# One GpSimd power behind each scatter of the sequence stage, in a fused state-space and mixture-of-experts layer

## The chip, the cores and the metric

The kernel runs on one core of a Trainium2 chip. The metric is device time of one execution in microseconds; before the change its median over three runs is 333.84 us (332.75 to 333.99).

## What is computed

A sequence layer with layernorm behind it, then a routed expert layer with layernorm behind it. The input is 2048 tokens of 128 features, all in float32.

```python
proj = x @ W_in.T                       # xp, z, B, C, dt for 16 heads of 8, state 16
dt = softplus(dt_low @ dt_W.T + dt_b)
# chunked scan over the sequence in chunks of 64: inside a chunk (y_intra)
# and from the carried state (y_cross); then D_param, rms norm, silu gate
x = layernorm(x + y @ W_out.T)

logits = -dist2(x, keys) + x @ rw.T + rb          # 16 experts
topv, topi = top_k(logits, 4)
w = softmax(topv)
hidden = gelu(x @ w1[e].T + b1[e])                # 512 hidden features
exp_out = hidden @ w2[e].T + b2[e]
x = layernorm(x + sum over the 4 chosen e of w * exp_out)
```

## The kernel before

All five engines have their instruction streams written by hand, each a function under one block; what orders them is waits on semaphores and, within an engine, the order of its stream. There are three stages.

The sequence stage goes over 16 tiles of 128 tokens, two to a pair, eight pairs. TensorE projects, scores and carries the state, VectorE and ScalarE take the products out of PSUM and scale them, and per pair VectorE ends with the router: the four best experts, and for each token and choice a slot, a row number in the table `xrows` in HBM, in which each expert has 2048 rows. `slots` (lines 1009 to 1016) writes these numbers to `sli` and raises `sli_dve`. GpSimd's `send(m_)` (lines 1495 to 1503) waits for a pair's four results and then issues eight indirect DMAs, one for each of two tiles and four choices: each scatters the 128 rows of a tile (140 floats each: the features, expert numbers, ids and gates) into `xrows`. Each of them raises one of the semaphores `sent`.

Between the stages VectorE builds a table of blocks out of the experts' counts (lines 1119 to 1165) and raises `tab_done`. SyncE waits for that table and then, at line 403, for all 16 scatters of each choice, before it reads the first block of rows back from `xrows` (`rows_in`, lines 405 to 420).

The expert stage goes over 72 blocks of rows, each of one expert or of two halves: TensorE turns the rows (line 691), multiplies by the first weights (707), ScalarE applies gelu, TensorE multiplies by the second weights (729), and GpSimd's `give` scatters the weighted results to `yrows` (1518). The last stage reads the four results of every token back, adds them to the token and normalizes.

GpSimd's stream is thus, in order: four copies that reorder the transposed input (line 1507), the eight calls of `send`, the 72 scatters of `give`. `ones` is a 128 by 128 tile that VectorE sets to 1.0 at line 1029, as the third of the memsets that raise `set_dve`.

Of the kernel before, what the change touches and what calls it, by code (L numbers as in the profile page):

```python
# [17 lines left out]
ALU = mybir.AluOpType  # L18
# [7 lines left out]
P = 128  # L26
D = 128
S = 2048
NT = S // P
# [5 lines left out]
E, TOPK, F = 16, 4, 512  # L35
# [63 lines left out]
def run_steps(eng, body, n, unroll, lo, last, top=None):  # L99


    hi = lo + (n - lo) // unroll * unroll
    for s in range(lo):
        if top and s % unroll == 0:
            top(Step(0, unroll, s, True))
        body(Step(0, unroll, s, True))
    with eng.Fori(lo // unroll, hi // unroll) as i:
        if top:
            top(Step(i, unroll, 0, False))
        for u in range(unroll):  # L110
            body(Step(i, unroll, u, False))
    for s in range(hi, last):
        if top and s % unroll == 0:
            top(Step(0, unroll, s, True))
        body(Step(0, unroll, s, True))


def wait_apart(eng, waits, past, past_value):


    waits = [(sem, v if isinstance(v, int) else eng.to_reg(v)) for sem, v in waits]
    eng.wait_ge(past, past_value)
    for sem, v in waits:
        eng.wait_ge(sem, v)
# [50 lines left out]
def block_and_moe(nc, d, debug=None):  # L175
    at, _ = const_table()
    with ExitStack() as ctx:
        def sb(name, shape, dt=F32):
            return ctx.enter_context(nc.sbuf_tensor(name, shape, dt))

        def sem(name):
            return ctx.enter_context(nc.semaphore(name))
# [12 lines left out]
        ones, chunk = sb("ones", [P, P]), sb("chunk", [P, 2, P])  # L195
# [76 lines left out]
        rp, g1, g2, pen = (sb(n, [P, NBP]) for n in ("rp", "g1", "g2", "pen"))  # L272


        warm = sb("warm", [P, 1])
        RB = 4
        used[0] = 0
        xb = [view(ROW) for i in range(RB)]
# [44 lines left out]
        def chunk_totals(g, k):  # L323
# [11 lines left out]
        ksq_done, ksq_mm, kb_done, wo_done0, set_dve, ones_dve, bf_done = (  # L335
            sem(n) for n in "ksq_done ksq_mm kb_done wo_done0 set_dve ones_dve bf_done".split())
# [36 lines left out]
        def expert_at(engine, k):  # L373
            _, regs = nc.values_load_multi_w_load_instructions(
                tbi[0:1, 0, bass.ds(k, 1)], engines=[engine], min_val=0,
                max_val=E - 1, skip_runtime_bounds_check_because="the table holds counts cut to E - 1")
            return regs[0]
# [62 lines left out]
        def _(pe):  # L440
# [50 lines left out]
            def key_squares(_):  # L491
                pe.wait_ge(ksq_done, 1)
                pe.wait_ge(fE_act, 1)
                pe.wait_ge(fC_act, 1)
                mm(bank[5][:, 16:16 + E], ones[:, :], ksq[:, :], start=True, stop=True).then_inc(ksq_mm, 1)
# [267 lines left out]
        def _(ve):  # L763
# [9 lines left out]
            def skip_weights(_):  # L773
                ve.wait_ge(ld["win"], 16)
                tt(wxd[:].rearrange("p (h w) -> p h w", h=H), winT[:, 0:D].rearrange("p (h w) -> p h w", h=H),
                   sm("D_param").unsqueeze(2).broadcast_to([P, H, HD]), ALU.mult).then_inc(wxd_done, 1)
# [716 lines left out]
        @block.gpsimd  # L1493
        def _(po):
            def send(m_):
                if m_ == 0:
                    po.wait_ge(zero_out, 16)
                for done in ("x2_dve", "pk_dve", "gate_dve", "sli_dve"):
                    po.wait_ge(s1[done], m_ + 1)
                for g in (2 * m_, 2 * m_ + 1):  # L1500
                    for k in range(TOPK):
                        po.indirect_dma_start(out=xrows, out_offset=bass.IndirectOffsetOnAxis(ap=sli[:, g, k:k + 1], axis=0),  # L1502
                                              in_=rows_all[:, g, :], in_offset=None).then_inc(sent[k], 16)

            for g in range(4):
                po.wait_ge(ld[f"xT{g}"], 16)
                po.tensor_copy(xTp[:, 4 * g:4 * g + 4, :].rearrange("d (m q) (s i) -> d m q s i", m=2, s=2),
                               xT_all[:, g * 4 * P:(g + 1) * 4 * P].rearrange("d (m s q i) -> d m q s i", m=2, s=2, q=NC)
                               ).then_inc(xTp_pool, 1)

            for m_ in range(NP):
                send(m_)


            def give(b):
                r = b.slot(RB)
                wait_apart(po, [(s3["yw_act"], b.count()), (s3["id_dve"], b.count())], zero_out, 16)
                po.indirect_dma_start(out=yrows, out_offset=bass.IndirectOffsetOnAxis(ap=idi[r][:, 0:1], axis=0),  # L1518
                                      in_=yw[r][:, :], in_offset=None, bounds_check=S * TOPK - 1,
                                      oob_is_err=False).then_inc(put[r], 16)  # L1520

            run_steps(po, give, NF, 4, LO3, NBLK)
# [40 lines left out]
```

## Time and profile before

| | before |
|---|---|
| median of three runs | 333.84 us |
| the profiled execution | 331.73 us |
| its span, first to last instruction | 329.9 us |
| TensorE, VectorE, ScalarE busy | 86%, 62%, 64% |
| GpSimd busy | 42%, 139.6 us |
| the 64 scatters of the sequence stage | 62.1 us busy |
| mean granted clock of TensorE | 0.936 |

Times in the profile count from the start of the span. Busy time is counted engine by engine; idle time ahead of an instruction is given with what ended it ("issue": nothing that the profile shows). A chain of waits is followed back from the last instruction, at each step to what released it.

### The profile page before, as it was taken

What the parts mean: (1) busy time and instruction counts of PE and PEld (TensorE: products, weight loads), DVE (VectorE), ACT (ScalarE), POOL (GpSimd) and SP (SyncE); (2) the same over time, 40 slices, a digit from 0 to 9 for tenths busy, and PEclk for the clock granted to TensorE, in tenths of its full rate; (3) what the DMA queues carried; (4) which work ended last, traced back from release to release, by engine and by line L of the source; (5) the groups of instructions that cost most, each with busy time, mean ns of one, the idle gap of its engine ahead of it and who ended that gap; (6) DMA issues with size and microseconds to landing.
All of it is one profiled execution on the core that took longest, in us unless ns stands there. A gap on an engine that the chain in (4) does not pass through costs nothing.

```text
span 329.9 us, 10872 instructions
## 1 busy us (share of the span) xinstructions
PE 284.0 (86%) x2945; PEld 253.3 (77%) x2946; DVE 204.8 (62%) x896; ACT 210.2 (64%) x728; POOL 139.6 (42%) x144
## 2 busy tenths in 40 slices
PE   2999999999999874213999999999999999997592
PEld 2986787887787753103999999999999999996471
DVE  2149688988988964674465655655665656652172
ACT  1494666656666522200888888888888888987065
POOL 1100003575575575670264654545544655434000
PEclk9999999999999975555999999999999999999899
DMA  7999900111111111111222222222222222200694
GB/s 229 269 350 348 445 12 17 55 56 45 47 56 35 55 55 39 50 61 43 54 70 76 67 67 78 67 66 81 66 68 79 68 68 69 49 18 9 209 337 92
DMA packets 25250, 33.18 MB, mean 101 GB/s; under 512 B 4299, under 2 KB 18020, under 8 KB 24832
## 3 DMA queue, kind: packets, MB, share of 16 engines
q1 hardware_dynamic: 20432, 23.29, 23.4%
q0 software_dynamic: 4352, 8.79, 7.8%
q10 hardware_dynamic: 432, 0.67, 0.7%
q8 instruction: 18, 0.29, 0.4%
q14 instruction: 16, 0.13, 0.1%
HBM read 21.76 MB, written 11.50 MB: 101 GB/s over the span
## 4 chain that ended last, share of the span: by engine, by line
PE 78%; DVE 7%; DMA 5%; issue 4%; ACT 3%; POOL 2%; SPq 1%; POOLq 0%; ACTq 0%; DVEq 0%
PE bank L707 18%; PE bank L729 17%; PE bank L702 4%; PE bank L526 4%; PE bank L512 4%; PE bank L503 4%; PE bank L691 3%; PE bank L755 3%; PE bank L719 3%; PE bank L551 2%; PE bank L564 2%; POOL xrows L1502 2%; PE bank L487 2%; PE bank L574 2%; PE bank L603 2%
## 5 line engine op out<-in xcount | busy, mean ns | idle before, releaser
L1518 POOL DMA_INDIRECT yrows<-shared,idi x72 | 75.0, 1041 | 82.0 <-ACT shared L1459 62.3
L1502 POOL DMA_INDIRECT xrows<-rows_all,sli x64 | 62.1, 970 | 77.1 <-DVE sli L1016 60.1
L1438 ACT ACTIVATE shared<-bank,shared 128x128 f32<-128x128 f32 x256 | 73.2, 369 | 20.5 <-PE bank L707 20.5
L707 PE MATMUL bank<-shared 128*128 128x128 f32 x512 | 69.2, 279 | 0.0
L729 PE MATMUL bank<-w2s,shared 128*128 x512 | 67.7, 275 | 0.0
L707 PEld LDWEIGHTS bank<-shared 128*128 128x128 f32 x512 | 63.8, 196 | 0.0
L729 PEld LDWEIGHTS bank<-w2s,shared 128*128 128x128 f32 x512 | 62.3, 192 | 0.0
L1204 DVE COPY shared<-w1s 128x644 f32 x64 | 32.8, 513 | 32.0 <-issue 31.2
L1423 ACT ACTIVATE shared<-bank 128x128 f32<-128x128 f32 x72 | 21.2, 294 | 16.7 <-PE bank L691 16.7
L1459 ACT ACTIVATE shared<-shared,idg 128x128 f32<-128x128 f32 x72 | 30.1, 420 | 1.4 <-DVE shared L1215 1.4
L691 PE MATMUL bank<-cst,shared 128*128 128x128 f32 x72 | 20.4, 284 | 8.2 <-DMA shared<-xrows 8.2
L1308 ACT ACTIVATE shared<-bank,small 128x256 f32<-128x256 f32 x64 | 25.0, 477 | 0.0
L876 DVE TENSOR_TENSOR shared<-bank,small 128x512 f32<-128x512 f32 x32 | 21.3, 683 | 0.2 <-issue 0.2
L1218 DVE TENSOR_TENSOR shared<-bank,shared 128x128 f32<-128x128 f32 x64 | 18.4, 287 | 3.4 <-PE bank L729 2.7
L1183 DVE TENSOR_REDUCE idg<-sel 128x2 f32<-128x8 f32 x72 | 11.6, 161 | 13.7 <-ACT shared L1459 10.6
L691 PEld LDWEIGHTS bank<-cst,shared 128*128 128x128 f32 x72 | 10.4, 145 | 10.3 <-issue 9.5
L1176 DVE SCALAR_TENSOR_TENSOR sel<-shared,tb 128x8 f32<-128x8 f32 x64 | 14.0, 219 | 6.9 <-issue 4.0
L512 PEld LDWEIGHTS bank<-xT_all,winT 128*128 128x128 f32 x128 | 16.1, 192 | 2.4 <-issue 0.5
L526 PE MATMUL bank<-shared 64*64 64x256 f32 x256 | 17.5, 389 | 0.2 <-issue 0.2
L512 PE MATMUL bank<-xT_all,winT 128*128 128x128 f32 x128 | 17.0, 276 | 0.0
L1434 ACT ACTIVATE shared<-bank,shared 128x64 f32<-128x64 f32 x64 | 14.0, 330 | 2.4 <-PE bank L702 2.4
L702 PEld LDWEIGHTS bank<-shared 128*128 128x128 f32 x128 | 15.2, 194 | 0.2 <-issue 0.2
(195 smaller groups left out, 481.1 us busy)
## 6 DMA issues: line engine op xcount, KB each, us to landing
shared<-xrows SPq DMA_DIRECT2D x64, 70.0 KB
w1s<-in_w1T SPq DMA_DIRECT2D x1, 4128.0 KB, 25.2
w2s<-in_w2T SPq DMA_DIRECT2D x1, 4096.0 KB, 23.4
w1s<-yrows SPq DMA_DIRECT2D x8, 512.0 KB, 7.8
yrows<-shared,idi POOLq DMA_INDIRECT x72
xrows<-zrow SPq DMA_DIRECT2D x1, 1120.0 KB, 14.1
xp_all<-in_xp SPq DMA_DIRECT2D x1, 1024.0 KB, 7.7
w1s<-in_b SPq DMA_DIRECT2D x1, 1024.0 KB, 21.7
```

Source lines behind the costliest of these rows:

```text
L512: m = mm(bank[2][:, k * P:(k + 1) * P], winT[:, c0:c0 + P], xT_all[:, t * P:(t + 1) * P], start=True, stop=True)
L526: m = mm(bank[3 + r][q * Q:(q + 1) * Q, j * 256:(j + 1) * 256], c_[half, 2 + j, q * Q:(q + 1) * Q], cbd[t % 2][half, j, q, :], start=True, ...
L691: pe.transpose(bank[0][:, 0:P], xb[b.slot(RB)][:, 0:D], ident).then_inc(s3["bt_mm"], 1)
L702: m = mm(bank[1 + u][:, f * P + h * HB:f * P + (h + 1) * HB], wh[:, f * P:(f + 1) * P], xbT[u][:, h * HB:(h + 1) * HB], start=True, stop=T ...
L707: m = mm(bank[1 + u][:, f * P:(f + 1) * P], w[:, f * P:(f + 1) * P], xbT[u][:, :], start=True, stop=True)
L729: m = mm(bank[5 + u][:, 0:D], hT[u][:, f * P:(f + 1) * P], w2s[:, bass.ds(ex, 1), f, :], start=(f == 0), stop=(f == FB - 1))
L1204: ve.tensor_copy(w1c[r][:], w1s[:, bass.ds(expert_of(mybir.EngineType.DVE, b), 1), :].rearrange("p o f -> p (o f)")).then_inc(s3["w1_dve"], 1)
L1308: m = act(cbd[t % 2][:, :, :, h * Q:(h + 1) * Q], bank[2][:, 0:2 * P].rearrange("p (j q i) -> p j q i", j=2, q=NC), cp, scale=sm("head4")[ ...
L1438: m = act(hT[u][:, f * P:(f + 1) * P], bank[1 + u][:, f * P:(f + 1) * P], ACT.Gelu, bias=w[:, F + f:F + f + 1])
L1459: act(yw[r][:], yb[u][:], cp, scale=idg[r][:, 1:2]).then_inc(s3["yw_act"], 1)
L1502: po.indirect_dma_start(out=xrows, out_offset=bass.IndirectOffsetOnAxis(ap=sli[:, g, k:k + 1], axis=0), in_=rows_all[:, g, :], in_offset=N ...
L1518: po.indirect_dma_start(out=yrows, out_offset=bass.IndirectOffsetOnAxis(ap=idi[r][:, 0:1], axis=0), in_=yw[r][:, :], in_offset=None, bound ...
```

## The change

Behind each scatter GpSimd raises a column of ones to the power of a column of ones and writes the result to a column of its own in a new scratch tile, `spacer`, that nothing reads. One wait is new, ahead of the first scatter, so that `ones` is written before it is read.

```diff
-        warm = sb("warm", [P, 1])
+        warm, spacer = sb("warm", [P, 1]), sb("spacer", [P, NT * TOPK])
...
                     for k in range(TOPK):
                         po.indirect_dma_start(out=xrows, out_offset=bass.IndirectOffsetOnAxis(ap=sli[:, g, k:k + 1], axis=0),
                                               in_=rows_all[:, g, :], in_offset=None).then_inc(sent[k], 16)
+                        i = g * TOPK + k
+                        po.tensor_tensor(spacer[:, i:i + 1], ones[:, 0:1], ones[:, 0:1], ALU.pow)
...
+            po.wait_ge(set_dve, 3)
             for m_ in range(NP):
                 send(m_)
```

## Rows read from the trace of the kernel before

**Rows 1.** Chain of waits from 138 us, columns start and length in us, what

```profile
138.01 0.18 DVE sli L1016
...
138.26 0.73 issue
138.99 0.96 POOL xrows L1502
...
147.86 2.30 DMA xrows<-rows_all,sli
...
154.27 0.47 PE bank L691
```

**Rows 2.** SyncE's own waits: total us, times, longest us

```profile
SPq L403 <- DMA xrows<-rows_all,sli: 119.5, 2, 118.3
```

**Rows 3.** GpSimd in order of time: start, length, instruction, idle before and releaser

```profile
0.25 0.10 POOL L1557 MEMSET const-float32-1.0<- 128x1 f32 x1
0.28 0.11 POOL L1557 MEMSET const-bfloat16-1.0<- 128x1 bf16 x1
...
7.87 1.73 POOL L1507 COPY xTp<-xT_all 128x512 f32<-128x512 f32 x3 [2.15 <-DMA xT_all<-in_xT]
53.53 1.13 POOL L1502 DMA_INDIRECT xrows<-rows_all,sli  x1 [43.93 <-DVE sli L1016]
54.96 0.96 POOL L1502 DMA_INDIRECT xrows<-rows_all,sli  x1 [0.30 <-issue]
...
65.90 0.96 POOL L1502 DMA_INDIRECT xrows<-rows_all,sli  x1 [2.26 <-DVE sli L1016]
...
78.27 0.95 POOL L1502 DMA_INDIRECT xrows<-rows_all,sli  x1 [2.57 <-DVE sli L1016]
...
90.93 0.95 POOL L1502 DMA_INDIRECT xrows<-rows_all,sli  x1 [2.87 <-DVE sli L1016]
...
103.20 0.96 POOL L1502 DMA_INDIRECT xrows<-rows_all,sli  x1 [2.26 <-DVE sli L1016]
...
115.47 0.96 POOL L1502 DMA_INDIRECT xrows<-rows_all,sli  x1 [2.26 <-DVE sli L1016]
...
127.88 0.95 POOL L1502 DMA_INDIRECT xrows<-rows_all,sli  x1 [2.58 <-DVE sli L1016]
...
138.99 0.96 POOL L1502 DMA_INDIRECT xrows<-rows_all,sli  x1 [1.32 <-DVE sli L1016]
```

**Rows 4.** Groups of instructions, GpSimd: busy us, mean ns, idle before and its releasers

```profile
L1502 POOL DMA_INDIRECT xrows<-rows_all,sli x64 | 62.1, 970 | 77.1 <-DVE sli L1016 60.1 <-issue 17.1
L1507 POOL COPY xTp<-xT_all 128x512 f32<-128x512 f32 x4 | 2.3, 616 | 6.8 <-DMA xT_all<-in_xT 6.8
```

**Rows 5.** Windows: busy us of each engine, then TensorE's clock, DMA share, GB/s

```profile
40.90:53.30 12.40, 12.39 (x179) 9.68 (x179) 10.79 (x48) 7.94 (x26) 0.00 (x0) 1.00 0.04 13
78.10:90.70 12.60, 12.38 (x180) 9.62 (x178) 11.13 (x49) 7.81 (x26) 7.66 (x8) 1.00 0.15 48
140.00:150.00 10.00, 1.44 (x2) 0.50 (x2) 6.95 (x37) 0.00 (x0) 6.74 (x7) 0.50 0.16 57
```

**Rows 6.** Groups of VectorE: first two from 26 to 53 us, rest from 53 to 140

```profile
L943 DVE TENSOR_SCALAR rows_all<-res,mv,rv 128x128 f32<-128x128 f32 x2 | 0.6, 344 | 0.4 <-ACT rv L1354 0.4
L994 DVE CAST rows_all<-i 128x8 f32<-128x8 uint32 x1 | 0.2, 163 | 0.0
...
L869 DVE TENSOR_TENSOR hs<-st,gm 128x128 f32<-128x128 f32 x21 | 5.8, 277 | 0.0
L943 DVE TENSOR_SCALAR rows_all<-res,mv,rv 128x128 f32<-128x128 f32 x14 | 4.6, 368 | 1.2 <-ACT rv L1354 0.3
L994 DVE CAST rows_all<-i 128x8 f32<-128x8 uint32 x7 | 1.4, 205 | 0.0
```

**Rows 7.** VectorE in order of time: a first memset, and the end of the table

```profile
1.10 0.17 DVE L1029 MEMSET ones<- 128x128 f32 x1
...
146.76 0.20 DVE L1153 CAST tbi<-rowat 128x80 int32<-128x80 f32 x1
```

## The prediction

> **What bounds the kernel now.** I read the chain of waits first, at the handover from the sequence stage to the expert stage, because the change touches only the scatters that lie there [rows 1]. The reader should see that from 138 to 154 us nothing but the last pair's eight scatters carries the time: VectorE's slot numbers are ready at 138.19, GpSimd starts the first scatter at 138.99 and the last at 147.86, that one lands 2.30 later at 150.16, SyncE's wait for the scatters ends there, and TensorE's first transpose of the expert stage follows at 154.27. SyncE's own waits say the same: it stood 118.3 us of its time at that line for the scatters and for nothing else [rows 2]. VectorE has what else this stretch needs, the block table, done at 146.96 [rows 7], before they land. So in this stretch a microsecond more on GpSimd between 138 and 148 is a microsecond more of kernel.
>
> Second, GpSimd's own order of time [rows 3]. Seven bursts start about 12.4 us apart, the eighth 11.1 after the seventh. Within a burst a scatter follows the one before after 0.30 us of idle. From the group of all 64 [rows 4] a scatter takes 0.970, and the 56 that are not first in a burst waited 17.1/56 = 0.305, so scatters stand 1.275 apart. The idle time ahead of bursts two to eight is 2.26, 2.57, 2.87, 2.26, 2.26, 2.58 and 1.32. That is what GpSimd has to spare.
>
> Third, the windows [rows 5]: with no scatter in them 12.4 us of the sequence stage hold 10.79 us of VectorE and 12.39 of TensorE; with eight scatters in them 12.6 us hold 11.13 and 12.38. The stage's pace comes from those two engines, and the scatters don't slow it.
>
> **The change part by part.** Removed: nothing. Moved: nothing; the order of each queue stays. Added: a wait on three of VectorE's first memsets, the last of which starts at 1.10 [rows 7]; behind it on GpSimd stand the scatters and who waits for them, but the first of those starts at 53.53, so it costs nothing. A scratch of 64 columns: nothing. And 64 powers, one behind each scatter, on the only engine that carries the chain at the handover. Nobody waits for a power by a semaphore, but the next scatter stands behind it on the same engine, and the last power has nothing of weight behind it: the expert stage's first scatter needs that stage's results, later than 154.
>
> Let e be what one power adds from one scatter's start to the next's. Seven powers lie between the eight scatters of the last burst, so at least 7e comes on the end. More comes when an earlier burst runs into the next. The spare idle of a gap is its length less the 0.30 that a scatter behind another has anyway: 1.96, 2.27, 2.57, 1.96, 1.96, 2.28 and 1.02, together 14.0. Counted back from the last scatter, its delay is the largest of 7e, 15e - 1.0, 23e - 3.3, 31e - 5.3, and so on to 63e - 14.0 (63 powers lie ahead of the last scatter, and all seven gaps are used up). The first term decides up to e = 0.13, the whole sum from about 0.3.
>
> The trace of before has no power, so e is bounded by other rows of GpSimd. From below: the one-column memsets start 0.03 apart [rows 3], which gives 7 x 0.03 = 0.2. Below nothing is excluded: the power is one more instruction on that engine, and what it could relieve is priced below. From above: another scatter, the longest kind that it shows here, 1.275, which gives 63 x 1.275 - 14.0 = 66.3. Between lies the 512-column copy, 0.616 long [rows 4]; three in a row take 1.73 [rows 3], so they start (1.73 - 0.616)/2 = 0.56 apart, and I take this. A power of one column has one element to a lane, which speaks for the memset; but a power is many steps of arithmetic and reads two operands where a memset reads none. It is nearest to the copy, which also reads a tile and writes one, in many steps, and makes no descriptors as the scatter does. The 0.30 idle ahead of a scatter could hide part of the power, if it is time in which the instruction is only being issued; but a scatter that had to wait starts 0.73 after its wait ends [rows 1], so in a burst most of that is hidden already beside the scatter before, and I hide nothing more.
>
> Sum: 63 x 0.56 = 35.3, less 14.0 of idle, gives 21.3 us. The last scatter then starts at about 169.2 in place of 147.86. The reading of rows, the experts and the end come after that unchanged: TensorE's clock is at 0.50, 1.2 GHz, in 140 to 150 already [rows 5], so a longer pause finds nothing more to lose there. The profiled execution of 331.73 (span 329.9) would be 353.0; the runs' median stands 2.1 above it, and 333.84 + 21.3 is 355.1.
>
> A rule of the Trainium skill would price e otherwise. GPSIMD Engine Reference, section Performance versus the Vector engine, gives 4497 ns for a two-operand add of 2048 columns, so by that an estimate for a column is next to nothing beyond the dispatch; it is for an add, and no run here shows it for a power. By that the time would be the first rival's.
>
> **The rivals.**
> First, not slower: the power is short and fits. The mechanism is that burst and powers stay inside the idle of the gaps, and the last burst alone pays. For it speaks the memset row, and the 0.30 that may cover it. At e = 0.10 it is 7 x 0.10 = 0.7, at 334.5; at the memset's spacing 334.0. It decides up to e = 0.18, where 15e - 1.0 is 1.7 us, half a per cent. Against it: the memset computes nothing.
>
> Second, the power is longer than any instruction that GpSimd shows here, the partitions or their steps taken in turn. Then all 63 stand on the path: at twice a scatter's spacing, 2.55, 63 x 2.55 - 14.0 = 147, at 481. No row shows such an instruction, and none excludes it.
>
> Third, VectorE is held up as well. VectorE's scaling of the carried state reads two operands from SBUF, as others of the pair do [rows 6]. If each of a pair's eight powers held up one such instruction for its whole 0.56, that is 4.5 us a pair, against 12.6 - 11.1 = 1.5 of VectorE's idle [rows 5]: the pair would take 15.6 in place of 12.6, over GpSimd's own 8 x 1.835 = 14.7. Over seven pairs the 0.9 between them is 6 us more, 361. Against it: the scatters beside VectorE cost that instruction nothing, 277 ns in the mean. The Trainium skill, SBUF — State Buffer, section Who interferes with whom, says a VectorE instruction with two SBUF inputs contends with a GpSimd instruction that reads SBUF, and that the later one is blocked until the other is through. No run here shows it yet.
>
> Fourth, a gain: the scatters' writing slows VectorE, and spacing them gives that back. The rows of VectorE before the first scatter and beside them differ by 344 to 368 ns for the normalising and 163 to 205 for the packing of ids [rows 6], so 2 x 0.024 + 0.042 = 0.09 a pair, 0.6 in seven, and only if e is under 0.05. That is 333.2 and less than can be told from nothing.
>
> **How the numbers follow.** GpSimd becomes the bound, e between 0.18 and 1.275: 0.55, with its value 355.1 and its own range of 335.5 to 400. Fits: 0.20. Longer than any row: 0.17. VectorE held up: 0.05. Gain: 0.03. A measurement here can tell about half a per cent, 1.7 us, from no change. Slower by more than that is 0.55 + 0.17 + 0.05 = 0.77, less 0.02 for powers at its edge: 0.75; within it 0.22; faster 0.03. The range starts where nothing changes, 332.8 by the lowest of the runs shown, and takes in the other end of the bounds, 400, and the near part of the second rival, to e = 1.5 (63 x 1.5 - 14.0 = 80.5, 414.3). What is left out is the rest of that rival and of the gain, under 2 in 10.
>
> **What would show it.** In GpSimd's order of time after the change: the spacing of two scatters of a burst is 1.275 + e, and this alone decides between forecast and first two rivals. If the forecast holds, no burst after the first begins with a wait for slot numbers, the last scatter starts near 169 and the expert stage keeps its length of about 180 us from the last landing to the end (329.9 - 150.2). If the first rival holds, gaps ahead of the bursts remain. If the third does, VectorE's two-operand instructions become longer and the pairs of the sequence stage take over 14.7. What would make the prediction wrong is a size, e, more than a path: 0.1 us in it is 6.3 us of the time.

## The result, and the profile after

The kernel with the powers takes 354.08 us in the median of ten runs (353.13 to 355.26), the one before 333.33 on the same chips (331.75 to 334.79): 20.75 us more. The means of the runs stand in a ratio of 1.0628, with a 95% interval of 1.0603 to 1.0654. The forecast was 355.1, from 21.3 us more. The profiled execution has a span of 352.3 us in place of 329.9.

The page's groups of GpSimd after the change (busy us, mean ns of one, idle before and what ended it) answer to [rows 4]:

```profile
L1502 POOL DMA_INDIRECT xrows<-rows_all,sli x64 | 66.7, 1042 | 56.6 <-DVE sli L1016 45.1 <-issue 11.3 <-DVE rows_all L1024 0.2
L1505 POOL TENSOR_TENSOR spacer<-ones 128x1 f32<-128x1 f32 x64 | 36.9, 577 | 2.1
```

A power is 0.577 us long, the scatter has grown from 0.970 to 1.042, and the idle ahead of a scatter that ends by "issue" has shrunk from 17.1/56 = 0.305 to 11.3/61 = 0.185. GpSimd's order of time answers to [rows 3]: first the start of the sequence of scatters, then a stretch around 150 us, the first scatter of the last burst at 157.44, then the end.

```profile
54.45 1.13 POOL L1502 DMA_INDIRECT xrows<-rows_all,sli  x1 [44.92 <-DVE sli L1016]
55.69 0.59 POOL L1505 TENSOR_TENSOR spacer<-ones 128x1 f32<-128x1 f32 x1
56.46 1.04 POOL L1502 DMA_INDIRECT xrows<-rows_all,sli  x1 [0.18 <-issue]
...
149.10 0.57 POOL L1505 TENSOR_TENSOR spacer<-ones 128x1 f32<-128x1 f32 x1
149.79 0.50 DVE L1204 COPY shared<-w1s 128x644 f32 x1 [0.74 <-DVE pm L1164]
149.85 1.34 POOL L1502 DMA_INDIRECT xrows<-rows_all,sli  x1 [0.18 <-issue]
...
157.44 1.04 POOL L1502 DMA_INDIRECT xrows<-rows_all,sli  x1 [0.18 <-issue]
...
168.36 1.04 POOL L1502 DMA_INDIRECT xrows<-rows_all,sli  x1 [0.18 <-issue]
169.43 0.57 POOL L1505 TENSOR_TENSOR spacer<-ones 128x1 f32<-128x1 f32 x1
170.19 1.03 POOL L1502 DMA_INDIRECT xrows<-rows_all,sli  x1 [0.19 <-issue]
```

The last two scatters stand 170.19 - 168.36 = 1.83 apart, where they stood about 1.26 apart before. Over all 63 distances it is (170.19 - 54.45)/63 = 1.837. The idle of one to three microseconds ahead of each burst, which [rows 3] shows seven times, is gone: each burst after the first begins with 0.18 of idle that ends by "issue", and only the first scatter of all waits for slot numbers, with its 44.92. (The group's line names VectorE for two more scatters, but these stand inside bursts and have the usual 0.18 to 0.19.) GpSimd runs from 54 to 171 us without a longer pause and is behind VectorE by then. The chain from 170 us (start, length, what) answers to [rows 1]:

```profile
170.19 2.37 DMA xrows<-rows_all,sli
...
172.57 0.03 SPq L403
...
176.60 0.48 PE bank L691
```

The same steps, 22.3 us later, and within 0.1 of the same lengths. From the last scatter's start to the end of the span it is 352.3 - 170.19 = 182.1, and it was 329.9 - 147.86 = 182.0: the stretch behind the handover is as long as it was. The windows (busy us of PE, PEld, DVE, ACT, POOL, then clock, DMA share, GB/s), to be held against [rows 5]:

```profile
78.10:90.70 12.60, 12.43 (x185) 9.68 (x181) 11.22 (x49) 7.92 (x27) 11.08 (x15) 1.00 0.13 43
...
150.00:160.00 10.00, 0.00 (x0) 0.00 (x0) 0.28 (x1) 0.00 (x0) 8.91 (x11) 0.50 0.12 36
160.00:170.00 10.00, 0.00 (x0) 0.00 (x0) 0.00 (x0) 0.00 (x0) 8.89 (x12) 0.50 0.11 39
```

In the sequence stage TensorE and VectorE do in 12.6 us what they did before; only GpSimd's share has grown, from 7.66 to 11.08. And there are now 20 us, from 150 to 170, in which the other compute engines do next to nothing. VectorE's rows beside the scatters, from 53 to 140 us, answer to [rows 6]:

```profile
L869 DVE TENSOR_TENSOR hs<-st,gm 128x128 f32<-128x128 f32 x21 | 5.8, 277 | 0.0
L943 DVE TENSOR_SCALAR rows_all<-res,mv,rv 128x128 f32<-128x128 f32 x14 | 4.2, 366 | 1.2 <-ACT rv L1354 0.3
L994 DVE CAST rows_all<-i 128x8 f32<-128x8 uint32 x7 | 1.2, 175 | 0.0
```

The instruction with two operands in SBUF (L869) takes 277 ns as before, so the powers don't hold it up; the other two are 2 and 30 ns shorter than beside unspaced scatters, 0.03 us a pair.

### The profile page after: what moved, and what is told of

Same layout as the page of the kernel before. It is cut to its first block, busy times and chain, and to the rows that moved or that the text cites. A ratio compares the mean times of both kernels' runs of the same rounds, so it can differ in the third digit from the quotient of the medians.

```text
span 352.3 us, 10939 instructions
## 1 busy us (share of the span) xinstructions
PE 284.3 (81%) x2945; PEld 253.3 (72%) x2946; DVE 205.0 (58%) x896; ACT 210.0 (60%) x728; POOL 182.0 (52%) x208
## 4 chain that ended last, share of the span: by engine, by line
PE 66%; POOL 17%; issue 5%; DVE 4%; DMA 4%; ACT 1%; SPq 0%; POOLq 0%; ACTq 0%; DVEq 0%
PE bank L707 17%; PE bank L729 16%; POOL xrows L1502 11%; POOL spacer L1505 6%; PE bank L702 4%; PE bank L526 4%; PE bank L512 3%; PE bank L503 3%; PE bank L691 3%; PE bank L755 2%; PE bank L719 2%; PE bank L487 2%; PE bank L551 2%; PE bank L564 1%; DMA small<-in_small 1%
## 5 line engine op out<-in xcount | busy, mean ns | idle before, releaser
L1521 POOL DMA_INDIRECT yrows<-shared,idi x72 | 75.9, 1054 | 80.5 <-ACT shared L1459 58.8
L1502 POOL DMA_INDIRECT xrows<-rows_all,sli x64 | 66.7, 1042 | 56.6 <-DVE sli L1016 45.1
L707 PEld LDWEIGHTS bank<-shared 128*128 128x128 f32 x512 | 63.9, 196 | 0.0
L1505 POOL TENSOR_TENSOR spacer<-ones 128x1 f32<-128x1 f32 x64 | 36.9, 577 | 2.1
L876 DVE TENSOR_TENSOR shared<-bank,small 128x512 f32<-128x512 f32 x32 | 21.3, 682 | 1.5 <-PE bank L526 1.3
L526 PE MATMUL bank<-shared 64*64 64x256 f32 x256 | 18.3, 403 | 0.2 <-issue 0.2
L512 PE MATMUL bank<-xT_all,winT 128*128 128x128 f32 x128 | 17.8, 285 | 0.0
```

The costliest lines, as they stand in the source:

```text
L512: m = mm(bank[2][:, k * P:(k + 1) * P], winT[:, c0:c0 + P], xT_all[:, t * P:(t + 1) * P], start=True, stop=True)
L526: m = mm(bank[3 + r][q * Q:(q + 1) * Q, j * 256:(j + 1) * 256], c_[half, 2 + j, q * Q:(q + 1) * Q], cbd[t % 2][half, j, q, :], start=True, ...
L707: m = mm(bank[1 + u][:, f * P:(f + 1) * P], w[:, f * P:(f + 1) * P], xbT[u][:, :], start=True, stop=True)
L1505: po.tensor_tensor(spacer[:, i:i + 1], ones[:, 0:1], ones[:, 0:1], ALU.pow)
```

## The experiments

The theory is the forecast's: a power costs e = 0.56 us of GpSimd's stream wherever it stands, and of that the kernel pays what the idle ahead of the bursts behind it doesn't take up. The rivals are that each power costs the kernel its share of 20.8 us, that the change from one kind of instruction to the other costs and not the power, and that any instruction at all would have this price.

**Powers behind the first two pairs only.**

```diff
-                        po.tensor_tensor(spacer[:, i:i + 1], ones[:, 0:1], ones[:, 0:1], ALU.pow)
+                        if m_ < 2:
+                            po.tensor_tensor(spacer[:, i:i + 1], ones[:, 0:1], ones[:, 0:1], ALU.pow)
```

> The powers stand only behind the 16 scatters of the first two pairs. Theory (a power adds e = 0.56 us to GpSimd's stream, and the idle ahead of the bursts takes it up): the two bursts run over by 16 x 0.56 - 2.0 = 7.0 us, and the idle ahead of the later bursts, 12 us, takes that up before the last one: no change, within 0.5 us of before. Rival (each power costs the kernel its share wherever it stands): 16/64 of 20.8, 5.2 us more.

332.94 us against 332.08, ratio 1.0013 (0.9987 to 1.0039): no change, and less than the rival's 5.2. GpSimd's order of time at the later bursts' first scatters:

```profile
103.75 0.96 POOL L1502 DMA_INDIRECT xrows<-rows_all,sli  x1 [0.30 <-issue]
...
115.40 0.96 POOL L1502 DMA_INDIRECT xrows<-rows_all,sli  x1 [1.75 <-DVE sli L1016]
...
138.12 0.95 POOL L1502 DMA_INDIRECT xrows<-rows_all,sli  x1 [1.32 <-DVE sli L1016]
```

The fifth burst still begins without a pause beyond the usual 0.30, the sixth waits 1.75 for its slot numbers again, and the last 1.32, as in [rows 3]. The 7 us were paid out of idle that was there.

**Powers behind the last pair only.**

```diff
-                        po.tensor_tensor(spacer[:, i:i + 1], ones[:, 0:1], ones[:, 0:1], ALU.pow)
+                        if m_ == NP - 1:
+                            po.tensor_tensor(spacer[:, i:i + 1], ones[:, 0:1], ones[:, 0:1], ALU.pow)
```

> The powers stand only behind the eight scatters of the last pair. Theory: seven of them lie between the first and the last scatter of the burst that the chain runs through, 7 x 0.56 = 3.9 us more, about 337.3. Rival (each power costs its share wherever it stands): 8/64 of 20.8, 2.6 us. Rival (the idle hides single powers): nothing.

337.57 us against 332.08, ratio 1.0157 (1.0114 to 1.0199), which is 3.8 to 6.6 us more: 3.9 lies at the lower edge, 2.6 and nothing lie outside. The burst in the profile is plainer than the times:

```profile
138.30 0.95 POOL L1502 DMA_INDIRECT xrows<-rows_all,sli  x1 [1.33 <-DVE sli L1016]
139.35 0.61 POOL L1506 TENSOR_TENSOR spacer<-ones 128x1 f32<-128x1 f32 x1
...
149.27 0.50 DVE L1204 COPY shared<-w1s 128x644 f32 x1 [0.74 <-DVE pm L1164]
...
149.34 1.34 POOL L1502 DMA_INDIRECT xrows<-rows_all,sli  x1 [0.18 <-issue]
...
151.47 1.03 POOL L1502 DMA_INDIRECT xrows<-rows_all,sli  x1 [0.19 <-issue]
```

From first to last scatter it is 13.17 in place of 147.86 - 138.99 = 8.87, so 4.3 more: seven times 0.56, 0.3 of a scatter that was longer than the rest (more on that below), and 0.1. The medians are 5.5 apart. The four runs have a mean granted clock of 0.917 to 0.923, where seven of the 13 before have 0.931 to 0.937; by an estimate from 4.3 us more at 0.50 in a span of 334, the longer pause makes only about 0.005 of that, so the times hold something besides the powers.

**Powers behind every second scatter.**

```diff
-                        po.tensor_tensor(spacer[:, i:i + 1], ones[:, 0:1], ones[:, 0:1], ALU.pow)
+                        if k % 2 == 0:
+                            po.tensor_tensor(spacer[:, i:i + 1], ones[:, 0:1], ones[:, 0:1], ALU.pow)
```

> The powers stand behind every second scatter, 32 in all. Theory: four powers a burst, 2.24 us, hardly pass the idle ahead of a burst; the largest of 4e, 8e - 1.0, 12e - 3.3, 16e - 5.3, 20e - 7.2 and so on is 4.0 us more, 337.3. Rival (half the powers, half the loss): 10.4 us more, 343.7.

337.56 us against 332.08, ratio 1.0144 (1.0099 to 1.0188), 3.3 to 6.2 us more. The forecast's 4.0 lies inside, half the loss for half the powers, 10.4, does not. In the profile the first scatter starts at 54.88 and the last at 152.74, 97.86 apart, where it was 147.86 - 53.53 = 94.33: 3.5 more, and no burst after the first waits for slot numbers. From the last scatter to the end it is 183.8 in place of 182.0, at a mean clock of 0.80 from 6 to 20 us behind that scatter, before 0.86. That goes with the execution and not with the powers: it is 183.7, at 0.79, with powers in the first two pairs only, which cost nothing. Half the powers cost far less than half, since the idle takes the same 14 us first.

**The same 64 powers, eight in a row behind each burst.**

```diff
-                        po.tensor_tensor(spacer[:, i:i + 1], ones[:, 0:1], ones[:, 0:1], ALU.pow)
+                for i in range(2 * m_ * TOPK, 2 * (m_ + 1) * TOPK):
+                    po.tensor_tensor(spacer[:, i:i + 1], ones[:, 0:1], ones[:, 0:1], ALU.pow)
```

> The same 64 powers, but eight in a row behind each pair's eight scatters. Theory: the last burst has none between its scatters, so 56 e - 14.0 with e = 0.56, 17.4 us more than before, some 3.4 us less than with the powers between the scatters. Rival (it is the change from one kind of instruction to the other that costs, not the power): in a row they cost much less, and the time is nearer to before than 10 us.

349.34 us against 332.08, 17.3 more (ratio 1.0496, 1.0447 to 1.0545), beside the theory's 17.4. The first burst's end in GpSimd's order of time:

```profile
63.43 1.07 POOL L1502 DMA_INDIRECT xrows<-rows_all,sli  x1 [0.30 <-issue]
64.61 4.38 POOL L1506 TENSOR_TENSOR spacer<-ones 128x1 f32<-128x1 f32 x8
69.16 1.04 POOL L1502 DMA_INDIRECT xrows<-rows_all,sli  x1 [0.18 <-issue]
```

With eight powers between them these two scatters stand 5.73 apart, without 1.26: 4.47/8 = 0.56 each. But this is the longest of the seven such places, which are 5.37 to 5.73 and 5.49 in the mean: less 1.275 that is 4.21/8 = 0.53 a power, against 1.837 - 1.275 = 0.56 when they alternate. So the changing of kinds costs 0.03 a power at most, and what the change calls spacing is nearly all plain occupancy. That the time meets 17.4 so closely is luck: from first to last scatter it is 164.72 - 54.39 = 110.33, 16.0 more than before, and 1.8 of the rest is a longer stretch behind the last scatter (183.9 for 182.0), again at a low clock, 0.78 from 6 to 20 us behind it.

**An addition in place of the power, and a memset.**

```diff
-                        po.tensor_tensor(spacer[:, i:i + 1], ones[:, 0:1], ones[:, 0:1], ALU.pow)
+                        po.tensor_tensor(spacer[:, i:i + 1], ones[:, 0:1], ones[:, 0:1], ALU.add)
```

> The power becomes an addition of the same two columns, behind each of the 64 scatters. Theory (the many steps of the power are the price): an addition of one column is short, e between 0.03 and 0.13, so 7e, 0.2 to 0.9 us more than before. Rival (any instruction of two operands on GpSimd has this price): e = 0.56 again, 20.8 us more.

```diff
-                        po.tensor_tensor(spacer[:, i:i + 1], ones[:, 0:1], ones[:, 0:1], ALU.pow)
+                        po.memset(spacer[:, i:i + 1], 1.0)
```

> The power becomes a memset of one column, which reads nothing. Theory: memsets follow one another in 0.03 us, so 7 x 0.03 = 0.2 us, no change that can be told. Rival (anything that stands between two scatters lays open what they overlap, up to the 0.30 of idle): e = 0.3, and 63 x 0.3 - 14.0 = 4.9 us more.

Neither changes the time: 332.68 and 332.70 against 332.31, ratios 1.0011 (0.9988 to 1.0033) and 1.0015 (0.9990 to 1.0039). The last two scatters in GpSimd's order of time, first with additions, then with memsets:

```profile
147.00 0.98 POOL L1502 DMA_INDIRECT xrows<-rows_all,sli  x1 [0.16 <-issue]
148.00 0.21 POOL L1505 TENSOR_TENSOR spacer<-ones 128x1 f32<-128x1 f32 x1
148.37 0.98 POOL L1502 DMA_INDIRECT xrows<-rows_all,sli  x1 [0.16 <-issue]
```

```profile
146.91 0.98 POOL L1502 DMA_INDIRECT xrows<-rows_all,sli  x1 [0.19 <-issue]
147.89 0.11 POOL L1505 MEMSET spacer<- 128x1 f32 x1
148.19 0.96 POOL L1502 DMA_INDIRECT xrows<-rows_all,sli  x1 [0.19 <-issue]
```

With additions the scatters stand 1.37 apart, so e = 0.11; 7 x 0.11 is 0.8 us, which these times can't tell from nothing. With memsets they stand 1.26 to 1.28 apart, as with nothing between them: the memset's 0.11 lies inside the 0.30 that was idle anyway. So the price is that of the operation, not of an instruction as such, and not of the two operands; that it comes from the many steps of a power is argued, and no run looks into the steps. GPSIMD Engine Reference of the Trainium skill, section Performance versus the Vector engine, has 4497 ns for an addition of 2048 columns, by which an estimate for one column is hardly more than its dispatch. With 0.20 for the addition, 0.09 over the memset, the trace agrees; the power's 0.577 is nearly three times that.

**Powers of eight columns, behind the last pair only.**

```diff
-                        po.tensor_tensor(spacer[:, i:i + 1], ones[:, 0:1], ones[:, 0:1], ALU.pow)
+                        if m_ == NP - 1:
+                            j = (i - NT * TOPK + 8) * 8
+                            po.tensor_tensor(spacer[:, j:j + 8], ones[:, 0:8], ones[:, 0:8], ALU.pow)
```

> Only behind the eight scatters of the last pair, but each power is of eight columns. If a power's price is one of the instruction and not of its columns: as with one column there, 7 x 0.56 = 3.9 us more than before. If it goes by columns: up to 8 x 0.56 = 4.5 us each, 7 x 4.5 = 31 us more.

343.74 us against 332.31, 11.4 more (ratio 1.0353, 1.0312 to 1.0393): between the two expectations, so neither held as it was put. The end of the burst:

```profile
156.29 1.03 POOL L1502 DMA_INDIRECT xrows<-rows_all,sli  x1 [0.20 <-issue]
157.36 1.67 POOL L1507 TENSOR_TENSOR spacer<-ones 128x8 f32<-128x8 f32 x1
159.22 1.03 POOL L1502 DMA_INDIRECT xrows<-rows_all,sli  x1 [0.20 <-issue]
```

Scatters 2.93 apart make e = 1.67, and 7 x 1.67 = 11.7 is what the kernel pays. Eight columns take 1.67, one 0.577: (1.67 - 0.577)/7 = 0.157 for a column more, and 0.42 that every power has, if each column costs the same (two widths can't show that).

**The wait at the handover, shortened in the kernel before.** If the handover is the bound, other work that lies in it must count like the powers. SyncE loads the row numbers of the first blocks behind its wait for the scatters, and the table they come from is there 3 us earlier.

```diff
             sp.wait_ge(tab_done, 1)
+            first = [sp.value_load(tbi[0:1, 1, bass.ds(k, 1)], min_val=0, max_val=E * S - P) for k in range(2)]
             for k in range(TOPK):
                 sp.wait_ge(sent[k], 16 * NT)
...
-                r = sp.value_load(tbi[0:1, 1, bass.ds(b.val(), 1)], min_val=0, max_val=E * S - P)
+                r = first[b.off] if b.peeled and b.off < len(first) else sp.value_load(...)
```

> The kernel before, without powers; SyncE loads the row numbers of the first two blocks ahead of its wait for the scatters instead of behind it. Theory (the handover is the bound, whatever lies in it): the loads of the first two blocks stood for about 0.9 and 0.5 us between the last scatter's landing and the second block's read, so 0.9 to 1.4 us less than before. Rival (the expert stage waits for something else as well, its weights or its own pace): nothing.

330.21 us against 332.31, ratio 0.9929 (0.9904 to 0.9955): a gain of less than one per cent, but clear of the spread. The chain at the handover:

```profile
148.21 2.30 DMA xrows<-rows_all,sli
...
150.52 0.03 SPq L404
...
150.59 0.05 SPq L421
...
150.74 1.81 DMA shared<-xrows
...
152.69 0.46 PE bank L692
...
154.04 1.73 PE bank L708 x8
```

The loads have left the chain. In the kernel before, TensorE's order of time has the first block's transpose here:

```profile
153.32 0.45 PE L691 MATMUL bank<-cst,shared 128*128 128x128 f32 x1 [7.71 <-DMA shared<-xrows]
```

That was 153.32 - 150.16 = 3.2 after the scatter's landing, and now it is 152.69 - 150.51 = 2.2. In [rows 1] the transpose of the second block, with which the chain goes on, came 154.27 - 150.16 = 4.1 after the landing, and here it begins at 153.59, 3.1 after it: 1.0 gained, as expected, and the span is 0.9 shorter. The medians show 2.1, and the rest goes with the granted clock. All six runs have a mean of 0.932 or more, where ten of the 23 before have 0.921 to 0.926. Runs of like clock stand 1.0 to 1.2 apart: 330.29 and 330.88 at 0.936 against 331.74 in the mean of the ten before at 0.935 to 0.937, and 329.40 against 330.44 at 0.940.

## Why the prediction came out

**What bounds the kernel** held. What lies on GpSimd or SyncE between the last slot numbers and the second block's read counted one for one where it was tried: powers in the last burst against it, two loads taken out for it. One reading was off without harm: 154.27 is the second block's transpose, not the first, which came at 153.32.

**The sum from the gaps** held in its form, and it was the part that decided. 64 powers of 0.577 are 36.9 us of GpSimd, and the kernel pays 20.75. The experiments test the form at four other places: 16 early powers cost nothing, eight late ones 4.3 in their burst where the form gave 3.9, 32 spread ones 3.5 between the first and the last scatter (5.5 in the times) where it gave 4.0, and 64 behind their bursts 16.0 (17.3) where it gave 17.4. The share of the powers is no guide to any of these.

**The price of a power** was right in the sum, 0.56, but not for the reason given, and that is luck: by the forecast's own words 0.1 more or less would have moved the time by 6.3 us. The copy of 512 columns was taken as the nearest row because of its many steps. But the copy takes at most 0.616/512 = 0.001 for a column, and the power 0.157 for a column more; they share their size here and nothing else that was measured. A change with eight columns would have been missed by 1.1 us a power from this row.

**"I hide nothing more"** was wrong as a step, and made no difference, again by luck. Of the 0.305 idle ahead of a scatter 0.12 is hidden when a power stands there, and the memset is hidden whole. What gives it back is that the scatter behind a power is 0.07 longer, with 0.03 of idle ahead of the power: 0.577 + 0.03 + 0.07 - 0.12 = 0.56. Why the scatter is longer there, no run shows.

**The rivals.** That the power fits fell at once with the distance of 1.83; it describes the addition instead. That it is longer than any row of GpSimd fell with 0.577. That VectorE is held up fell with 277 ns for an instruction with two operands in SBUF, before and after. Eight of these 21 run beside a power and take 0.26 to 0.30, as the others do; one lies wholly inside a power:

```profile
106.95 0.57 POOL L1505 TENSOR_TENSOR spacer<-ones 128x1 f32<-128x1 f32 x1
107.09 0.26 DVE L869 TENSOR_TENSOR hs<-st,gm 128x128 f32<-128x128 f32 x1
```

By the rule in SBUF — State Buffer of the Trainium skill, section Who interferes with whom, the later of the two would have waited for the other's end. This trace doesn't agree: 107.09 + 0.26 is 0.17 ahead of it. The gain was not found.

**The clock** was as forecast: 0.50 in the pause, which is 1.2 GHz, before and after, and nothing more was lost for the pause being 20 us longer: from 6 to 20 us behind the last scatter the mean is 0.86 before and 0.84 after.

The profiled executions are 22.4 us apart and the medians 20.75, because the execution profiled before was a short one, 331.73 where the median is 333.33. Its first scatter started at 53.53 and the one after the change 0.92 later, at 54.45; the other 21.4 are the sum's. The forecast had no term for such a shift, and the powers don't make it: without any, in the kernel with the moved loads, the first scatter starts at 54.77. In the ten kept profiles it starts the later, the lower TensorE's granted clock was from 20 to 30 us: 1.00 in the one before, 0.88 with 53.72 (powers in the first two pairs), 0.83 with 54.45 after the change and with 54.88 (every second scatter). After the change the clock was at 0.50, 1.2 GHz, for about 3 us there while TensorE was busy throughout; why it fell in that execution and not in the one before, no run shows. For the cost of the change the medians are the better measure.

## What to carry to other kernels

An engine that works in bursts has a store of idle time, and an instruction added to it costs what is left once the gaps behind it are used up: write down the gaps, sum from the last one backwards, and take the largest. Price an unknown operation by itself and not by a neighbour of like size, since on GpSimd a memset, an addition and a power of the same column were 0.11, 0.20 and 0.58 us long. And where a trace shows one engine alone between two stages, look for what stands behind the wait that could stand ahead of it: two loads moved were worth the 1.0 us that the sum gave.

## What had not been expected

A scatter on GpSimd can take longer beside a VectorE copy of a weight tile from SBUF to SBUF, and it matters which began first. Twice a scatter began 0.06 to 0.07 behind such a copy at the handover, 149.85 after the change and 149.34 with powers in the last pair only, and both times it took 1.34 in place of 1.03, beside a copy of 0.50. In the kernel before, the same copy starts at 149.80, a microsecond after the last scatter has been issued, and so never meets one there. But its expert stage has both orders many times:

```profile
183.20 0.50 DVE L1204 COPY shared<-w1s 128x644 f32 x1 [0.48 <-issue]
183.25 1.30 POOL L1518 DMA_INDIRECT yrows<-shared,idi  x1 [0.53 <-issue]
...
187.04 0.98 POOL L1518 DMA_INDIRECT yrows<-shared,idi  x1 [0.91 <-ACT shared L1459]
187.09 0.50 DVE L1204 COPY shared<-w1s 128x644 f32 x1 [0.48 <-issue]
```

From 160 to 275 us the nine scatters there that began 0.05 to 0.17 behind a copy's start took 1.19 to 1.30. The 36 in which a copy began took 0.98 to 1.08, and the 12 that began at most 0.04 behind one took 0.98. The Trainium skill, SBUF — State Buffer, section SBUF: two separate sides, says that a VectorE copy of this kind locks GpSimd out of the ports over which it writes descriptors. These rows agree where the copy began first by 0.05 or more: such a scatter is lengthened by 0.2 to 0.3, which is less than the copy.
